# Attention products with the probabilities as stationary operand, two projection banks, and key-head copies shared evenly by two queues

## The edit

Products: the probabilities (128x56, f32) become the stationary operand and the 18 value columns the moving one, so that results come out with queries on partitions. They go straight to one of two banks `pv_ps`, by chunk parity, from which DVE normalises; the copy `take_products`, the transposes `turn_products`, the buffer `pvt` and their semaphores are gone. The order of the 8 matmuls of a pair now alternates between the two halves of the output partitions. Projections: two banks of their own are used in turn throughout, and a projection waits for the reading of the one before the last. Key heads: heads 4 to 7 of the copies into `kx` are issued by POOL, heads 0 to 3 by SP (6 to 7 and 0 to 5 before).

```diff
@@ -28,7 +28,6 @@
 S8 = NH * L
 VW = 4 * 36
 PW = VW // 2
-PVT = 10
 KXW = NH * UW
 RB, WB = 4, 32
 WH = W // 2
@@ -591,23 +590,21 @@
         vx = setup.vx
         mm = [sb(f"mm{u}", [128, PAIRS * NH], BF16) for u in range(2)]
         prob = [sb(f"prob{t}", [128, NH, L], F32) for t in range(3)] + [setup.mask_f[0]]
-        pvt = sb("pvt", [128, PVT, 2, 64], F32)
         rec = [sb(f"rec{u}", [128, PAIRS * NH], F32) for u in range(2)]
         ident, ident_b, both, mask_f, mt, bias, bv = setup.ident, setup.ident_b, setup.both, setup.mask_f, setup.mt, setup.bias, setup.bv
         w1, w2, w1v, w2v = setup.w1, setup.w2, setup.w1v, setup.w2v
 
         s_ps = [al.ps(f"s_ps{u}", [128, 512], F32) for u in range(2)]
         st_ps = [al.ps(f"st_ps{u}", [128, 512], F32) for u in range(2)]
-        pvt_ps = al.ps("pvt_ps", [128, 2, 256], F32)
-        pv_ps = al.ps("pv_ps", [128, 8 * 128], F32)
-        pj = [al.ps("pj", [128, 512], F32)[:, :], pv_ps[:, 512:1024]]
+        pv_ps = [al.ps(f"pv_ps{u}", [128, 512], F32) for u in range(2)]
+        pj = [al.ps(f"pj{u}", [128, 512], F32)[:, :] for u in range(2)]
         turned = s_ps[1][:, :].bitcast(BF16)[0:PAIRS * NH, 0:128]
 
         cleared = sem("cleared")
         x_clear, q_clear = sem("x_clear"), sem("q_clear")
         x_mask = sem("x_mask")
         kmask_in, kmask_put = setup.kmask_in, [sem(f"kmask_put{w}") for w in range(2)]
-        pvt_clear = sem("pvt_clear")
+        pv_clear = sem("pv_clear")
         mvt_set = [sem(f"mvt_set{u}") for u in range(2)]
         ones_one, ones_set = sem("ones_one"), sem("ones_set")
         eyes = sem("eyes")
@@ -624,7 +621,6 @@
         qk_proj, v_proj = sem("qk_proj"), sem("v_proj")
         s_done, mt_done = sem("s_done"), sem("mt_done")
         st_done, pv_done = sem("st_done"), sem("pv_done")
-        pvt_out, sel_done = sem("pvt_out"), sem("sel_done")
         qk_high, qk_low, exp_done = sem("qk_high"), sem("qk_low"), sem("exp_done")
         v_sb = sem("v_sb")
         max_done, neg_done = sem("max_done"), sem("neg_done")
@@ -723,13 +719,12 @@
             n = chunk(i, v, 3 + c)
             return n if n[0].rows else None
 
-        K_SP, K_POOL = range(0, 6), range(6, NH)
+        K_SP, K_POOL = range(0, 4), range(4, NH)
         Q_SP, Q_POOL = range(0, 4), range(4, NH)
         S_EARLY = 6
         MAXIMA_AT = 1
         PROJECT_AT = {1: (0, 0), 2: (0, 1), 3: (1, 0), 4: (1, 1)}
         VALUES_AT = {1: 0, 4: 1}
-        TURN_AT = 2
         NORMALISE_AT = 3
         BUILD_AT = (3, 5)
 
@@ -739,7 +734,7 @@
 
         def bank(i, which):
 
-            return pj[which if i.rows and i.at == 0 else 0]
+            return pj[which]
 
         def head_rows(t, width, s, n, col):
 
@@ -893,7 +888,6 @@
                 pool.memset(qx[1][:, :, :].rearrange("p s t -> p (s t)").bitcast(F32), 0.0).then_inc(q_clear, 1)
                 fill_k(pool, i, 0, K_POOL, kx_in_sw)
                 pool.wait_ge(q_clear, 1)
-                pool.memset(pvt[:, :, :, :].rearrange("p n h q -> p (n h q)"), 1.0).then_inc(pvt_clear, 1)
                 fill_q(pool, i, 0, Q_POOL, qx_in_sw)
                 pool.wait_ge(x_clear, 2)
                 fill_k(pool, i, 1, K_POOL, kx_in_sw)
@@ -927,7 +921,7 @@
                 else:
                     if v % 2 == 0 and th == 0:
                         pe.wait_ge(v_sb, cnt(i, v, 1, 0) if i.rows else NCH)
-                    wait(pe, qk_low, cnt(i, v, 2, th))
+                    wait(pe, qk_low, cnt(i, v, 2, th - 1))
                 if i.rows:
                     at = CW * v + HALF * th
                     x = xn[i.at][:, at:at + HALF].rearrange("p (a b) -> p a b", b=PAIRS)
@@ -1027,29 +1021,19 @@
             def products(g):
 
                 wait(pe, exp_done, 2 * g + 2)
-                wait(pe, pvt_out, g)
                 for n in (2 * g, 2 * g + 1):
                     i, v, j = place(n)
                     if j == 0:
                         wait(pe, vx_done, cnt(i, v, 4, 4))
-                    for h in range(2):
-                        for a in range(4):
+                        wait(pe, norm_done, cnt(i, v, 1, -1))
+                        if n < 2 * 7:
+                            pe.wait_ge(pv_clear, v + 1)
+                    for a in range(4):
+                        for h in range(2):
                             at = VW * j + 36 * a + 18 * h
-                            ins = pe.matmul(pvt_ps[32 * a:32 * a + 18, n % 2, 64 * h:64 * h + L], vx[v][:, at:at + 18],
-                                            prob[n % 4][:, 4 * h + a, :], start=True, stop=True)
+                            ins = pe.matmul(pv_ps[v % 2][64 * h:64 * h + L, 18 * (4 * j + a):18 * (4 * j + a) + 18],
+                                            prob[n % 4][:, 4 * h + a, :], vx[v][:, at:at + 18], start=True, stop=True)
                 ins.then_inc(pv_done, 1)
-
-            def turn_products(i, v):
-
-                wait(pe, pvt_out, groups(pair(i, v, PAIRS)))
-                wait(pe, norm_done, cnt(i, v, 1, 0))
-                if is_first(i, v):
-                    pe.wait_ge(v_sb, 4)
-                for j in range(PAIRS):
-                    ins = pe.transpose(pv_ps[0:120, 128 * j:128 * j + 128],
-                                       pvt[:, pair(i, v, j) % PVT, :, :].rearrange("p h q -> p (h q)")[:, 0:120],
-                                       ident[:, :])
-                ins.then_inc(sel_done, 1)
 
             def first():
                 i = Image(0, True)
@@ -1086,17 +1070,13 @@
                             scores(*n1, j + S_EARLY)
                     elif is_there(*n2):
                         scores(*n2, j - (PAIRS - S_EARLY))
-                    if j == TURN_AT and not is_first(i, v):
-                        turn_products(*chunk(i, v, -1))
                     if projected(i, v, j):
                         project(*projected(i, v, j))
                     if valued(i, v, j):
                         project_v(*valued(i, v, j))
 
             loop(pe, body, first)
-            last = Image(B - 1, False), 3
             products(14 * NCH // 2 - 1)
-            turn_products(*last)
 
 
         @block.scalar
@@ -1145,16 +1125,6 @@
                     rows_ = slice(64 * r, 64 * r + L)
                     act.activation(dst[rows_, :, :, h, r, 0:8], src[rows_, :, :, h, :], ACT.Copy).then_inc(vx_done, 1)
 
-            def take_products(g):
-
-                n = 2 * g
-                act.wait_ge(pv_done, g + 1)
-                if n + 1 >= PVT:
-                    act.wait_ge(sel_done, (n + 1 - PVT) // PAIRS + 1)
-                act.activation(pvt[:, n % PVT:n % PVT + 2, :, 0:L],
-                               pvt_ps[:, :, 0:128].rearrange("p n (h q) -> p n h q", q=64)[:, :, :, 0:L],
-                               ACT.Copy).then_inc(pvt_out, 1)
-
             def clear(t, a, b):
 
                 act.activation(t[0:64, a:b, :].rearrange("p s t -> p (s t)").bitcast(F32),
@@ -1162,7 +1132,7 @@
 
             def first():
                 i = Image(0, True)
-                for t in (st_ps[0][:, :], st_ps[1][:, :], pvt_ps[:, :, :].rearrange("p h q -> p (h q)")):
+                for t in (st_ps[0][:, :], st_ps[1][:, :]):
                     act.activation(t, setup.blank[:, 0:1].to_broadcast([128, 512]), ACT.Copy)
                 for v in range(2):
                     for th in range(2):
@@ -1181,16 +1151,12 @@
                 negate(i, 0)
                 act.wait_ge(mvt_set[0], PAIRS)
                 fill_max(act, i, 0, mx_first)
-                act.wait_ge(pvt_clear, 1)
 
             def body(i, v):
                 n1, n3 = chunk(i, v, 1), chunk(i, v, 3)
                 turn = i.known and i.rows and i.at == B - 1
                 for j in range(PAIRS):
                     exps(i, v, j)
-                    n = pair(i, v, j)
-                    if n and n % 2 == 0:
-                        take_products(n // 2 - 1)
                     if projected(i, v, j):
                         high(*projected(i, v, j))
                     if j == MAXIMA_AT and is_there(*n1):
@@ -1203,7 +1169,6 @@
                         mask_k(act, 1, MASK_ACT.index(j))
 
             loop(act, body, first)
-            take_products(14 * NCH // 2 - 1)
 
 
         @block.vector
@@ -1242,8 +1207,8 @@
             def normalise(i, v):
 
                 u = v % 2
-                wait(dve, sel_done, cnt(i, v, 1, 1))
-                got = pv_ps[0:120, 0:PAIRS * 128].rearrange("p (n k) -> p n k", k=32)[:, :, 0:18]
+                wait(dve, pv_done, groups(pair(i, v, PAIRS)))
+                got = pv_ps[u][0:120, 0:PAIRS * 72].rearrange("p (n k) -> p n k", k=18)
                 got = got.rearrange("p n (r d) -> p n r d", r=2)
                 sums = rec[u][0:120, :].rearrange("p (n r) -> p n r", r=2)
                 dve.reciprocal(sums, got[:, :, :, 8]).then_inc(rec_done, 1)
@@ -1261,6 +1226,7 @@
                     for th in range(2):
                         low(i, v, th)
```

(1 more changed line is left out.)

## The computation

```python
x = x + dwconv3x3(x)                                  # (16, 56, 56, 64)
q, k, v = proj(layernorm(x))                          # 8 heads of 8 channels
lepe = dwconv5x5(v)
attn_w = softmax(einsum('bhqnd,bhknd->bhnqk', q, k) + mask_w)
vw     = einsum('bhnqk,bhknd->bhnqd', attn_w, v)      # along each row
attn_h = softmax(einsum('bqwnd,bkwnd->bwnqk', q, k) + mask_h)
out    = einsum('bwnqk,bknwd->bqwnd', attn_h, vw)     # along each column
x = x + (out + lepe) @ out_w + out_b
x = x + gelu(layernorm(x) @ fc1_w + fc1_b) @ fc2_w + fc2_b
```

## Baseline

| what | value |
|---|---|
| time, median of 3 runs (lowest, highest) | 378.91 us (378.21, 379.51) |
| profiled execution: its own time; span of its slowest core | 378.46 us; 376.6 us |
| spans of the 8 cores; mean granted PE clock | 373.5 to 376.6 us; 0.855 to 0.865 |
| whole span, busy: PE, DVE, ACT, POOL | 76%, 67%, 65%, 45% |
| 110 to 130 us, busy of 20: PE, DVE, ACT; granted clock | 19.53, 12.02, 14.15 us; 1.00 |
| 170 to 190 us, the same | 17.09, 16.53, 12.59 us; 1.00 |
| 230 to 250 us, the same | 19.32, 10.54, 13.76 us; 1.00 |
| copy of the products, ACT, line 1154 | 56 of 355 ns |
| transposes, PE, line 1049 | 280 ns each in the record, seven in a row |

### Profiler output for the unedited kernel

One profiled execution on the slowest core, in us unless ns is written; L12 is line 12 of the kernel. 1 busy time (PEld: TensorE's weight loads), 2 busy tenths in 40 slices (PEclk: granted clock), 3 DMA queues, 4 the chain that ended last, 5 costly groups with the idle time before them and its releaser, 6 DMA issues. The chain is left out here.

```text
span 376.6 us, 13022 instructions; the slowest of 8 cores (373.5 to 376.6 us)
## 1 busy us (share of the span) xinstructions
PE 286.9 (76%) x5318; PEld 188.9 (50%) x5318; DVE 251.8 (67%) x470; ACT 246.0 (65%) x466; POOL 168.0 (45%) x229
## 2 busy tenths in 40 slices
PE   2966601557589899888889999999669785777994
PEld 2766601421346555354544555555457775445663
DVE  4949978686546667776886566561269596688721
ACT  5992845488367678875667667666469725367871
POOL 8589888373032321313203141311064991259960
PEclk9998655555689999999999999999955696669999
DMA  3962076305677667756645675631149618001112
GB/s 80 182 137 45 5 158 146 91 21 140 139 154 154 140 128 135 154 108 152 130 106 121 126 161 122 144 58 25 23 100 183 125 30 147 4 0 26 45 44 66
DMA packets 82579, 38.16 MB, mean 101 GB/s; under 512 B 74072, under 2 KB 76440, under 8 KB 82520
## 3 DMA queue, kind: packets, MB, share of 16 engines
q1 hardware_dynamic: 79348, 35.02, 44.9%
q0 software_dynamic: 2496, 2.20, 2.3%
q10 hardware_dynamic: 676, 0.11, 0.2%
HBM read 9.08 MB, written 8.03 MB: 45 GB/s over the span
## 5 line engine op out<-in xcount | busy, mean ns | idle before, releaser
L1238 DVE TENSOR_REDUCE att_mm<-att_s_ps 128x8 bf16<-128x448 f32 x112 | 68.8, 622 | 39.5 <-PE att_s_ps L989 36.1
L1132 ACT ACTIVATE att_prob<-att_st_ps 128x448 f32<-128x448 f32 x84 | 45.1, 542 | 24.9 <-PE att_st_ps L1023 23.8
L782 POOL DMA_DIRECT2D band_lo<-att_mneg x16 | 8.3, 524 | 77.6 <-ACT att_mneg L1120 70.1
L1038 PEld LDWEIGHTS att_pvt_ps<-att_prob,set_vx 128*18 128x18 f32 x1344 | 18.7, 98 | 26.7 <-ACT set_mask_f L1132 10.1
L1038 PE MATMUL att_pvt_ps<-att_prob,set_vx 128*18 128x56 f32 x1344 | 27.7, 216 | 4.9 <-ACT set_mask_f L1132 2.7
L1114 ACT ACTIVATE att_qk_hi<-att_pj,set_bias 128x392 bf16<-128x392 f32 x28 | 16.4, 586 | 20.8 <-PE att_pj L940 20.5
L1219 DVE SCALAR_TENSOR_TENSOR att_qk_lo<-att_pj,set_bias,att_qk_hi 128x392 bf16<-128x392 f32 x28 | 17.4, 622 | 15.7 <-ACT att_qk_hi L1114 15.6
L1146 ACT ACTIVATE set_vx<-att_vf 56x224 f32<-56x224 f32 x64 | 25.8, 404 | 1.2
L940 PE MATMUL att_pj<-xn,set_w 128*64 128x392 bf16 x112 | 17.7, 397 | 11.2 <-DVE att_qk_lo L1219 6.4
L989 PE MATMUL att_s_ps<-band_hi,set_q_unit 120*56 120x448 bf16 x112 | 23.1, 413 | 4.1 <-DVE att_mm L1238 2.2
L989 PE MATMUL att_s_ps<-inputs 120*56 120x448 bf16 x112 | 21.2, 367 | 2.4 <-issue 2.3
(11 more groups left out here) (240 smaller groups left out, 860.9 us busy)
## 6 DMA issues: line engine op xcount, KB each, us to landing
att_k_hi<-att_qk_hi SPq DMA_DIRECT2D x16, 196.0 KB, 3.5
att_k_lo<-att_qk_lo SPq DMA_DIRECT2D x16, 196.0 KB, 4.2
pos_total<-inputs SPq DMA_DIRECT2D x4, 448.0 KB, 7.2
inputs<-in_x SPq DMA_DIRECT2D x16, 105.0 KB, 3.9
inputs<-v_scratch SPq DMA_DIRECT2D x16, 105.0 KB, 3.5
x_scratch<-pos_total SPq DMA_DIRECT2D x16, 98.0 KB
att_q_hilo<-att_qk_hi SPq DMA_DIRECT2D x8, 196.0 KB, 3.2
att_q_hilo<-att_qk_lo SPq DMA_DIRECT2D x8, 196.0 KB, 3.7
```

The lines of the kernel that those rows point to most:

```text
L1038: ins = pe.matmul(pvt_ps[32 * a:32 * a + 18, n % 2, 64 * h:64 * h + L], vx[v][:, at:at + 18], prob[n % 4][:, 4 * h + a, :], start=True, st ...
L1132: act.activation(out, src, ACT.Exp).then_inc(exp_done, 1)
L1238: dve.tensor_reduce(mm[v % 2][:, NH * j:NH * j + NH], s_ps[j % 2][:, 0:S8].rearrange("p (s k) -> p s k", k=L), AX.X, ALU.max).then_inc(max ...
```

## On the chip

The edit saved 3.1% of the run time.

| | before | changed |
|---|---|---|
| time, median (lowest, highest) of 4 runs each | 378.56 us (376.49, 379.51) | 366.26 us (366.23, 366.83) |
| ratio, 95% interval | | 0.9686 (0.9644 to 0.9728) |
| spans of the cores in the profiled execution | 373.5 to 376.6 us | 359.1 to 364.4 us |
| attention, from the first score with keys on partitions to DVE's last product, middle of the cores | 171.9 us | 157.2 us |
| the same, slowest core | 172.2 us | 159.1 us |

The kernel is 12.3 us faster (378.56 - 366.26). Predicted were 366 us. The difference lies in the attention: on the slowest core it is 13.1 us shorter, and the phases around it together 0.9 us longer. On the middle core it is 14.7 us shorter; the slowest core of the changed kernel has a stretch at a lower granted clock, 0.50 from 175 to 180 us, that the seven others do not have in the attention.

The account below looks back on a forecast made before the run. PE was taken to set the attention's pace, ahead of ACT and DVE. 378.9 - 14.6 - 4 - 1.3 + 3.5 + 3 = 365.5, say 366 us, 8 times in 10 between 357 and 379 us.

Parts of the forecast that it names:

- The transposes are on PE's path: Attention, PE: from the start of the seven transposes to the next scores 0.91 us, removed in 16 chunks, saving 14.6 us.
- Sixteen products (32 records) take 0.58 us in the new form: Attention, PE: 18 ns a record, 0.58 us instead of 0.52 us per sixteen products, costing 3.5 us over 56 groups.
- The waits for a projection bank: Attention, PE: most of 5.1 us of projection waits go with the second bank, plus a few short ones, saving 4 us.
- ACT's 20 us of copies: Attention, ACT: the removed copies were not the limit and count for nothing alone.
- The shared key copies: Key-head copies shared between SP and POOL: nothing that can be priced changes.
- The end of the attention: Attention's end: one copy (0.36 us) and one set of transposes with hand-overs fewer, saving 1.3 us.
- DVE, busy 16.5 of 20 us in one stretch: Attention, DVE: it takes back some 3 us of the gain.
- The prediction's way to end slower: Attention products: f32 loads not hidden, 30 ns a record, +25 us over 56 groups, about 384 us; chance of slower 0.14.

## Looking back

### Why the prediction held, and which of its steps did not

The forecast of 366 us met the 366.26 us measured (before: 378.56 us), but its steps did not all hold: one term was far too small, and what made up for it had been priced at nothing. **The main cause of the gain**: about 3.3 us (2 to 5 by the interval) come from the products and transposes proper, and about 8.5 us from three kinds of waits that the change takes away beside them. That was measured with one projection bank, an idle ACT copy and the old split of the key heads all put back: 374.79 us, against 378.06 us for the kernel before on the same chips. Put back one at a time they cost 3.1 us (bank), 2.8 us (copy) and 4.4 us (split), 10.3 us in sum, so they overlap. The traces say the same of the attention on the middle core: it takes 171.9 us before and 157.2 us after, 167.1 us with all three put back, and 161.9, 161.4 and 162.0 us with one of them (bank, copy, split). Within the 3.3 us, the alternating order of the halves and the two product banks were not tried apart.

- *The transposes are on PE's path, 0.91 us for seven, 14.6 us in all.* Right. The kernel before with six of the seven transposes left out of 15 chunks took 9.3 us less, where the starts on PE gave 0.65 x 15 = 9.8 us. Besides, the seven start 0.30 us after the scores ahead of them (238.99 to 239.29 us), where scores follow each other at 0.2 us: an estimated 1.6 us more over 16 chunks that the sum left out.
- *Sixteen products (32 records) take 0.58 us in the new form instead of 0.52 us, 18 ns a record, 3.5 us in all.* This term of the sum was mis-sized, and it is the step that failed: they take 0.80 to 0.85 us, 25 ns a record, some 17 us over 56 groups. The pace is set by the f32 weight load: with 32 instead of 56 columns loaded, a record took 16 ns, 0.4 ns less for each column. The prediction leaned on bf16 records of the value projection, with 56 columns loaded and 64 streamed, under 15 ns each, and took it that such a load can be hidden where the output halves alternate; in f32 it is not. The f32 row of the MLP, 29 ns with the same 56 columns loaded, was the better neighbour. The Trainium skill, "TensorE: Matmul & The Clock Gate", section "LDWEIGHTS (loading the stationary operand)", prices a load by its number of columns. The traces agree that the price grows with the columns. By its figure of P / 1.2 ns the load would take an estimated 47 ns for 56 columns; measured at a granted clock of 1.00 were 25 ns for load and matmul together, and the measurement decides.
- *The step into the products, left out of the sum.* Not foreseen. The step from the last scores to the first product is 0.29 us before and 0.23 us after in the median of the groups without a wait (238.16 to 238.47 us before, 227.10 to 227.29 and 231.86 to 232.09 us after), which over 56 groups is 3 to 4 us. With 32 columns loaded, in the same order and to the same banks, it was 0.31 us again (228.62 to 228.93 us): it goes with the number of loaded columns. Why stays open. It agrees with the whole: net, the new products cost PE some 14 us, the transposes with their start and the shorter end saved 14.6 + 1.6 + 1.0 = 17.2 us, which leaves some 3 us, and 3.3 us were measured for the two together.
- *The waits for a projection bank, 5.1 us in the trace before, are worth 4 us with a few short ones.* Right in kind: 3.1 us came back with the single bank, 4.7 us on the middle core. The few short waits around the products were not tested apart.
- *ACT's 20 us of copies count for nothing alone.* Wrong: an idle copy of about the same length in the same place costs 2.8 us. ACT is busy 60 to 70% of the time, but PE waits for single exponentials: 15 times and 5.6 us with the copy, 4 to 7 times and 2.3 to 3.4 us without.
- *The shared key copies change nothing that can be priced.* Wrong: with the old split alone put back the kernel took 4.4 us more by the medians, 2.6 to 6.1 us by its single executions. The trace of before had a wait of 2.3 us by PE put down to "issue", before the scores that need these copies. It ended 0.2 us after the landing of the copy of the query part, which SP had issued late, behind six key copies at some 0.6 us each. A price for about half of the effect could have been had from that row; where the other half arises was not isolated.
- *The end of the attention, one copy and one set of transposes shorter, 1.3 us.* About right: from the last group of products to the end of DVE's last instruction it was 269.20 to 272.51 us, and is 257.66 to 259.94 us, 1.0 us less.
- *DVE, busy 16.5 of 20 us in one stretch, takes back 3 us.* Too much. PE's waits for DVE's maxima are 2.3 us on the slowest core, where they were 2.6 us; in the median of the cores they rose from 2.2 to 3.2 us, so that DVE took back 1 us.

In sum the products held PE some 14 us longer than forecast, and the quicker entry (3 to 4), the key copies (4.4), ACT (2.8) and the milder DVE (2) gave about 13 us that were not forecast. That the two nearly cancel is luck, and the forecast number was met by it as much as by its reasons. The prediction's way to end slower, a kernel at 384 us because f32 loads cannot be hidden at 30 ns a record, had the mechanism half right: the loads are not hidden (25 ns), and without the three kinds of waits taken away the gain would have been only 3.3 us.

### What to carry to other kernels

Making the wide f32 operand stationary to spare a transpose trades streamed columns for loaded ones: price it by an f32 row with as many loaded columns in the same profile, never by a bf16 one. Look at each wait of the engine in program order before the change, also one put down to "issue" and one for a half-busy engine: here three such kinds of waits, of 2 to 5 us each in the trace, carried 8.5 of 12 us. And an engine that becomes free soon meets the next limit, here above all the round trip of the row result through memory: with 32 instead of 56 columns loaded, 4 to 9 us less work on PE, the kernel became about 2 us faster.

### What the runs showed of the hardware that was not expected

- An f32 record's pace rises by 0.4 ns for each loaded column (16 ns at 32, 25 ns at 56, with 18 columns streamed), although successive loads go to alternate halves of the columns; with bf16, 56 loaded and 64 streamed columns went at under 15 ns.
- With 56 f32 columns loaded the step from the scores into the products is shorter (0.19 to 0.23 us) than with 32 or 18 (0.28 to 0.31 us).
- A wait of PE can cost more than its length. With 32 queries loaded, one core had an idle stretch of 3.9 us before the products, and the granted clock was 0.51 for the following 5 us; another core, with 1.70 us in the same place, stayed at 1.00 and finished its attention 6.7 us earlier (152.5 against 159.2 us), of which the clock is a part. In the changed kernel the slowest core has a stretch at the lower level, 0.50 from 175 to 180 us, after waits of only 0.26 and 0.96 us, with PE busy 0.95 of the 2.00 us from 172 to 174 us; core 0 was busy 1.28 and 1.24 of 2.00 us from 172 to 176 us and kept 1.00.
